# A fused two-layer kernel: in the stage that joins the layers, the recurrence's imaginary products move from GpSimd to VectorE, and GpSimd issues all gathers before all dispatches

**Profile.** The page is one execution under the profiler, slowest core; times in us unless marked ns, Lnnn a source line. Parts: engine busy times, 40 slices in busy tenths (PEclk is TensorE's granted clock), DMA queues, the critical chain, the costliest instruction groups (busy, mean ns, idle before and its releaser), DMA issues. The chain is left out here.

```text
span 2073.8 us, 26748 instructions
## 1 busy us (share of the span) xinstructions
PE 1621.7 (78%) x8992; PEld 1279.3 (62%) x8992; DVE 1276.2 (62%) x2584; ACT 884.3 (43%) x1533; POOL 632.6 (31%) x426
## 2 busy tenths in 40 slices
PE   5989897955999269999999635542399999999870
PEld 2434353513888268888888424432399999989870
DVE  4767676764675757777777489995234343343465
ACT  1675747561433135454444225432245343453320
POOL 4002020001144634333344456445211100111246
PEclk8989798986988679999999856765699999999985
DMA  8400000000011544444443411002213222122225
GB/s 293 178 1 2 1 0 0 1 1 30 1 41 41 188 137 152 150 138 140 139 148 117 148 54 54 28 34 72 93 37 91 75 92 75 41 85 75 77 71 165
DMA packets 116797, 169.27 MB, mean 82 GB/s; under 512 B 9960, under 2 KB 84584, under 8 KB 116592
## 3 DMA queue, kind: packets, MB, share of 16 engines
q1 hardware_dynamic: 104432, 134.75, 19.9%
q0 software_dynamic: 12288, 33.57, 5.0%
HBM read 106.10 MB, written 62.18 MB: 81 GB/s over the span
## 5 line engine op out<-in xcount | busy, mean ns | idle before, releaser
L2170 PE MATMUL ex_gp<-ex_hT,w_part 128*128 128x432 f32 x1152 | 249.4, 372 | 28.8 <-DVE ex_aT L2276 25.4
L2170 PEld LDWEIGHTS ex_gp<-ex_hT,w_part 128*128 128x128 f32 x1152 | 222.3, 196 | 44.4 <-DVE ex_aT L2276 31.3
L2199 PE MATMUL ex_yp<-ex_aT,w_part 128*128 128x432 f32 x1152 | 231.4, 360 | 0.0
L2228 ACT ACTIVATE ex_gp<-ex_gp 128x432 f32<-128x432 f32 x192 | 99.7, 519 | 297.8 <-PE ex_gp L2170 297.8
L2199 PEld LDWEIGHTS ex_yp<-ex_aT,w_part 128*128 128x128 f32 x1152 | 214.8, 188 | 8.7
L2276 DVE TENSOR_TENSOR ex_aT<-ex_gp,ex_aT 128x432 fp32r<-128x432 f32 x192 | 114.0, 606 | 134.9 <-ACT ex_aT L2232 134.9
L2136 POOL TENSOR_TENSOR w_part<-staging_all,w_part 128x2048 fp32r<-128x2048 f32 x14 | 63.8, 4580 | 377.4 <-ACT w_part L2224 377.4
L2031 DVE TENSOR_TENSOR ex_aT<-ex_a,ex_aT 128x512 fp32r<-128x512 f32 x92 | 160.2, 1741 | 2.3
L1969 PE MATMUL ex_dd<-ex_w_part,ex_aT 128*128 128x256 f32 x1104 | 143.5, 287 | 1.7
L1958 PE MATMUL ex_gp<-ex_hT,ex_w_part 128*128 128x512 f32 x552 | 142.1, 393 | 2.1 <-DVE ex_hT L2020 2.1
L1958 PE MATMUL ex_up<-ex_hT,ex_w_part 128*128 128x512 f32 x552 | 140.7, 391 | 0.0
(11 more groups left out here) (363 smaller groups left out, 3314.6 us busy)
## 6 DMA issues: line engine op xcount, KB each, us to landing
slots<-zero SPq DMA_DIRECT2D x70, 256.0 KB, 4.2
staging_all<-L_ffn_w SPq DMA_DIRECT2D x16, 1024.0 KB, 9.3
ex_rows<-slots SPq DMA_DIRECT2D x23, 512.0 KB, 4.0
y<-ex_ysb SPq DMA_DIRECT2D x23, 512.0 KB, 3.0
ex_rows<-slots SPq DMA_DIRECT2D x24, 432.0 KB
y<-ex_ysb SPq DMA_DIRECT2D x24, 432.0 KB
staging_all<-L_ffn_gate_w SPq DMA_DIRECT2D x12, 512.0 KB, 4.9
staging_all<-L_ffn_up_w SPq DMA_DIRECT2D x12, 512.0 KB, 5.9
```

The source lines that it names most:

```text
L2170: mm = pe.matmul(gp[f % NA][:, 0:BLK], w_part[s // NB1 % 2][:, pw, c:c + P], hT[:, ph, k, :], start=k == 0 and q == 0, stop=k == KD - 1 an ...
L2199: mm = pe.matmul(yp[j][:, 0:BLK], w[:, pw, c:c + P], aT[:, pa, k, :], start=k == 0 and q == 0, stop=k == FK - 1 and q == 2)
L2228: act.activation(gp[f % NA][:, 0:BLK], gp[f % NA][:, 0:BLK], ACT.Silu).then_inc(a_ready, 1)
```

**Old kernel.**

| what | value |
|---|---|
| median of three runs | 2076.97 us (2073.08 to 2078.88) |
| profiled execution, its own time | 2075.51 us |
| span of that execution in the profile | 2073.8 us |
| PE busy | 1621.7 us (78%) |
| DVE (VectorE) busy | 1276.2 us (62%) |
| ACT (ScalarE) busy | 884.3 us (43%) |
| POOL (GpSimd) busy | 632.6 us (31%) |
| granted TensorE clock, mean | 0.869 of full speed |

**Task.**

```python
x = x + gb * _L0_ffn_ref(h, ...)                  # first layer: adds the two chosen experts' rows
h = _layernorm(x, axis=-1) * (1 + ca) + sa
x = x + ga * _L1_attn_ref(h, ...)                 # a complex recurrence along the sequence
h = _layernorm(x, axis=-1) * (1 + cb) + sb
x = x + gb * _L1_ffn_ref(h, ...)                  # routes each token to two slots, then the experts
# _L1_attn_ref:
ph = exp(-(pr * pr + pi * pi)) * exp(1j * arctan2(pi, pr))
prog = power(ph, arange(length))
filt = prog * (init_real + 1j * init_imag)
conv = causal convolution of x with filt along the sequence
out = (conv + last * prog * ph).real
```

**Change tried.** GpSimd loses both of its multiplications of the recurrence; VectorE does them beside the real ones, in the order real, imaginary for each `k`. What is left to GpSimd in this stage are the indirect DMAs: the gathers of batches 0 to 3, each tile of them waiting for ScalarE to have read the buffer that it overwrites, and then the dispatches of batches 0 to 3, each waiting for its routing.

```diff
-            def before_scan(b):
-                pool.wait_ge(hT_done, (b + 1) * KD * NGB)
-                if b > 0:
-                    pool.wait_ge(y_ready, b * KD)
-                for k in range(KD):
-                    pool.tensor_tensor(r[:, k, 1, :], coef[:, 1, k, :], hT[:, k, :], ALU.mult).then_inc(pre_im, 1)
-
-            def past_scan(b):
-                for k in range(KD):
-                    pool.wait_ge(scanned, (b * KD + k) * 2 + 2)
-                    pool.tensor_tensor(r[:, k, 1, :], rot[:, 1, k, 0:SEQ], r[:, k, 1, :], ALU.mult).then_inc(turned_im, 1)
...
             gather(1)
-            for p in range(1, BATCH + 3):
-                if p - 1 < BATCH:
-                    before_scan(p - 1)
-                if p - 1 < BATCH:
-                    past_scan(p - 1)
-                if 0 <= p - 3:
-                    send(p - 3)
-                if p + 1 < BATCH:
-                    gather(p + 1)
+            for b in range(2, BATCH):
+                gather(b)
+            for b in range(BATCH):
+                send(b)
...
                 for k in range(KD):
-                    dve.tensor_tensor(r[:, k, 0, :], coef[:, 0, k, :], hT[:, k, :], ALU.mult).then_inc(pre_re, 1)
+                    for i, ready in enumerate((pre_re, pre_im)):
+                        dve.tensor_tensor(r[:, k, i, :], coef[:, i, k, :], hT[:, k, :], ALU.mult).then_inc(ready, 1)
...
-                    dve.wait_ge(scanned, (b * KD + k) * 2 + 1)
-                    dve.tensor_tensor(r[:, k, 0, :], rot[:, 0, k, 0:SEQ], r[:, k, 0, :], ALU.mult).then_inc(turned_re, 1)
+                    for i, ready in enumerate((turned_re, turned_im)):
+                        dve.wait_ge(scanned, (b * KD + k) * 2 + i + 1)
+                        dve.tensor_tensor(r[:, k, i, :], rot[:, i, k, 0:SEQ], r[:, k, i, :], ALU.mult).then_inc(ready, 1)
```

**After the run.** The edit hardly moved the run time (-0.36%).

The changed kernel takes 2068.57 us (median of 13 runs, 2067.57 to 2072.42), the kernel before 2076.77 us (median of 13, 2073.08 to 2081.97). The ratio is 0.9964 with a 95% interval of 0.9955 to 0.9973, so the change saves 5.6 to 9.3 us. The profiled execution of the changed kernel has a span of 2066.6 us against 2073.8 us.

A forecast was written before the change was run, and what follows sets the result against it. VectorE was taken to bound the joined stage. Added products of 18 us less 24.4 us of contention gave -6.4 us, taken as -6 us for a possible TensorE wait: 2071 us, range 2064 to 2077 us.

The forecast's parts named there:

- moving the products: VectorE's path in the recurrences: four more products a batch cost 4.5 us, 18 us over four batches.
- 24.4 us of contention: VectorE's stops beside GpSimd's products: about 7.8 and 7.2 us in batches 0 and 1, about 4.7 each in 2 and 3.
- the gathers and the dispatches: GpSimd in the joined stage: has slack, gathers already land before ScalarE wants them; freeing GpSimd gives nothing by itself.
- indirect DMAs hardly slow VectorE: GpSimd's indirect DMAs beside VectorE's work: hardly any slowing, seen in the rows before; no term in the sum.
- a wait of 1.1 us for TensorE in one period: Period 2 of the joined stage: a wait for TensorE of 1.1 us may swallow some of the gain.
- the sum of 6.4 us: Joined stage: 18 us of added products less 24.4 us of contention gives -6.4 us, taken as -6 us.
- the opening of the stage: Joined stage ahead of the first recurrence: the prediction has no term for it.
- The strongest way to the other side: Indirect DMAs beside scans stop VectorE, or stops were partly hidden: 10 us more, 2081 us; slower by over 0.3%: 0.09.

**Why the prediction was right, and where its parts were off.**

The main cause of the gain: a multiplication of two tensors on GpSimd held VectorE's instructions for longer than VectorE needs to do that multiplication itself. With GpSimd's sixteen products left out altogether the stage's recurrences were 22.3 us shorter; with VectorE doing them they were 5.4 us shorter. VectorE bounds the recurrences, so the work that was moved onto the bottleneck made the bottleneck shorter. The other part of the gain, 1.9 us, arose ahead of the recurrences, in the stage's opening, from TensorE's clock. In all the kernel went from 2076.77 to 2068.57 us, ratio 0.9964 (0.9955 to 0.9973).

- The prediction said that moving the products would cost 4.5 us a batch, 18 us in all, at 1.13 us for one. The sixteen products took 18.2 us on VectorE. Against a kernel in which nobody computes them, the four recurrences were 16.9 us longer: VectorE was busy 17.3 us more in them and idle 0.4 us less. Right, to about 1 us.
- It said that 24.4 us of contention would come back. Instruction by instruction it was 24.5 us: every pair of scans takes 4.6 us, where six of the eight had taken about 6.67 us, products with the coefficient table take 1.2 instead of 1.76 us on average, and the small operation that was held for 1.86 us takes 0.17 us. On the path it was 22.3 us. That these rows were contention, and not VectorE waiting for GpSimd's results, was the assumption under this term. It was shown: with unused products put back on GpSimd, whose results nobody awaits, the kernel took 2090.31 us, 21.7 us more than the changed kernel, and the pairs of scans took 5.47 us beside them.
- The Trainium skill (SBUF — State Buffer, Who interferes with whom) says that a VectorE instruction with two SBUF inputs contends with a GpSimd instruction that reads SBUF, because its second input comes through a shared read interface, and that one with at most one SBUF input, outside the two-port performance modes, does not. The traces agree: scans, products and additions of two SBUF tensors grew, the additions that take one operand from PSUM kept their 0.68 us, and the batch statistics, which read one tensor, took 2.71 us in both kernels although GpSimd's products ran beside them before. That page also says, of the two-port modes, that whoever issues first holds the shared ports for its whole instruction and the other blocks fully. In the kernel before, these operations on two f32 tensors show the same picture (GpSimd's and VectorE's timelines):

```profile
1364.50 4.64 POOL L2428 TENSOR_TENSOR md_r<-md_coef,md_hT 128x1024 f32<-128x1024 f32 x2 [8.73 <-ACT md_hT L2606]
...
1364.57 2.71 DVE L2760 BATCH_NORM_STATS2 stats<-x 128x6 f32<-128x256 f32 x8 [0.16 <-DVE put L2888]
1367.31 1.85 DVE L348 TENSOR_TENSOR ntmp<-stats 128x8 f32<-128x8 f32 x1
```

The statistics run through. The small operation behind them, which takes 0.17 us elsewhere, ends at 1369.16 us, just after GpSimd's second product, which ends at 1369.14 us. It was held until that product was over.

- It gave the gathers and the dispatches no worth. With the products on VectorE but the issue held back to its old places in the order the kernel took 2068.05 us, ratio 0.9945, the whole gain. Right. It also said that indirect DMAs hardly slow VectorE. Right: its scans take 2.34 us on average with the DMAs beside them and with the DMAs moved away. The hold goes the other way, which the prediction did not say: the mean issue of a dispatch grew from 1.02 to 1.26 us, on an engine that had 16 us of slack at the end.
- It let a wait of 1.1 us for TensorE in one period take something off the sum of 6.4 us. That wait went away, one of 1.41 us appeared a period later, and the waits at the end grew by 1.15 us; the recurrences gave 5.4 us. The size was about right, but the wait that the prediction named was not the one that took it.
- The step that was off is a term put at nothing: the opening of the stage. It forecast no change ahead of the first recurrence, and 1.9 us of the two traces' 7.3 us in the stage lie there. In the changed kernel TensorE's matmuls ran there without a gap, and its granted clock reached the upper level (1.00) about 5 us after the first of them; in the kernel before they had a gap of 0.7 us, and it took about 9 us. VectorE waits for these matmuls. With it the median gain is 8.2 us (the two traces' spans differ by 7.2 us) instead of the forecast 6 us, inside the range. That the median lies more than 0.3% below the kernel before hangs on these 1.9 us, which were not in the sum: so far the result is luck, while the 5.4 us of the recurrences are what was forecast. Both traces of the kernel before show the slow opening, and the traces of the changed kernel and of three variants the fast one, so it is no accident of one run. What shifts the gap is not known, and that the gap delays the clock is inferred from these traces and not tried.
- The strongest way to the other side, in which the stops were hidden or the indirect DMAs stopped VectorE as the products did (2081 us), did not happen. The kernel without the imaginary products, 22.3 us shorter in its recurrences, shows that the stops were not hidden, and VectorE's scans of 2.34 us beside the DMAs show the other half.

**What to carry to other kernels.**

Before work is given to GpSimd because it has slack, look at what VectorE's two-tensor instructions cost while it runs: here a product of 128 x 1024 on GpSimd cost VectorE about 1.5 us on average (24.5 us over 16) and 1.13 us when VectorE did it itself. The sign is an instruction whose mean is well above that of its shortest instances (3.12 against 2.3 us for the scans) with no idle time before it. Beside the batch statistics, which read one tensor, such work cost VectorE nothing; whether moving it there, or to another engine, would beat moving it to VectorE was not tried.

**What the runs showed of the hardware.**

- Indirect DMAs issued by GpSimd are held too. Beside VectorE's scans and products one issue took about 1.9 to 2.0 us, up to 3.03 us, instead of 0.95 to 0.97 us, and the issues fell into step with VectorE's instructions. The means were 1.26 us (dispatches) and 1.22 us (gathers); with the issue moved behind each batch's rotations they were back at 1.01 and 0.98 us. VectorE lost nothing measurable to them: its scans took 2.34 us either way.
- GpSimd's two products of 128 x 1024 took 4.66 us beside VectorE's one-tensor and small operations and 6.69 us beside its products and scans, while VectorE's two products took 4.53 instead of 2.35 us: both engines lose when they contend.
- In both traces with a gap of 0.7 us in TensorE's work at the stage's opening, its granted clock stayed at 0.50 about 4 us longer after its first matmul than in the trace without a gap, and the opening, in which VectorE waits for TensorE, was 1.9 us longer. With a gap of 0.32 us, in another kernel, the opening was as short as without one.
